# Experts on tokens sorted by expert, instead of all four experts on every token

## What was changed

The experts layer is now two stages. In the first (routing), ten slots handle the eight units of 512 tokens: norm, transpose, gate and one-hot as before; then PE turns one-hot counts into a place for each token within its expert's region, and POOL sends each row (its 128 normed channels, its 128 residual channels and its token number, 1028 bytes) to that place in DRAM, four transfers of 128 rows by index list for each unit. Seventeen small DVE steps then work out, for 19 tiles of 256 rows, which expert each has and at which row it starts. The regions begin with rows that carry a token number out of range.

In the second stage each tile is loaded by SP from DRAM at a row read from a register, ACT copies its expert's weights (128 x 1024 floats) and biases to a fixed buffer, PE transposes the rows and runs four matmuls of 256 columns to the hidden layer and eight back, DVE adds the residual, and POOL sends 256 rows to their token numbers in DRAM in two transfers. There are four input buffers; a tile's load waits until the rows of the tile four before it have landed. The first experts layer goes through a tensor in DRAM, from which X is loaded again; the last one sends its rows to the output. Both stages are written out without a loop.

```diff
+TOKENS = NB * T
+TR = 256
+REGION = TR + TOKENS
+NTILE = TOKENS // TR + NE - 1
+RW = 2 * C + 1
+U32 = mybir.dt.uint32
...
-        HID = [q[:, :].bitcast(F32).rearrange("p (c t) -> p c t", c=HC) for q in q_tiles[0:2]]
+        k32 = [k[:, :].bitcast(F32) for k in k_tiles]
+        HID = [q[:, :].bitcast(F32)[:, 0:HC * TR].rearrange("p (c t) -> p c t", c=HC) for q in q_tiles[0:2]]
+        WC = [k32[1][:, 0:2 * DH], k32[1][:, 2 * DH:], k32[2][:, 0:2 * DH]]
+        b1c = sb("b1c", [P, 3, HC])
+        b2c = sb("b2c", [3, 3, 2 * C], BF16)
+        RES = k32[2][:, 2 * DH:].rearrange("p (r t c) -> p r t c", r=4, t=2)
+        ROWS = PR[:, :, :].rearrange("p a t -> p (a t)")[:, 0:8 * RW]
+        SRC = ROWS.rearrange("p (m t c) -> p m t c", m=2, t=4)
+        SRC_ID = ROWS.bitcast(U32).rearrange("p (m t c) -> p m t c", m=2, t=4)
+        IN = ROWS.rearrange("p (r t c) -> p r t c", r=4, t=2)
+        IN_ID = ROWS.bitcast(U32).rearrange("p (r t c) -> p r t c", r=4, t=2)
+        OHS = sb("OHS", [P, 2, 16])
+        ohsum = sb("ohsum", [P, NE])
...
+        tile_u = sb("tile_u", [P, 2, NTILE], U32)
...
+        rows_dram = nc.dram_tensor("rows_dram", (NE * REGION, RW), F32).ap()
+        x_mid = nc.dram_tensor("x_mid", (TOKENS, C), F32).ap()
...
-            pool.tensor_tensor(X[:, e_cols(b)], X[:, e_cols(b)], X1[:, e_cols(b)], ALU.add).then_inc(S["e_acc"], 1)
         def dve_e_norm(dve, b):
             dve.wait_ge(S["e_rstd"], b.n * 4 + 4)
-            wait(dve, S["e_xT"], b.n)
+            wait(dve, r_sent[b.m], b.use * 64)
             for t in range(4):
-                dve.tensor_scalar(XN[:, t * P:(t + 1) * P], X1[:, e_cols(b, t)], rs[:, 3, t:t + 1], None,
+                dve.tensor_scalar(SRC[:, b.m, t, 0:C], X1[:, e_cols(b, t)], rs[:, 3, t:t + 1], None,
                                   ALU.mult).then_inc(S["e_normed"], 1)
+        def dve_e_src(dve, b):
+            dve.tensor_tensor(SRC[:, b.m, :, C:2 * C], X[:, e_cols(b)].rearrange("p (t c) -> p t c", t=4),
+                              X1[:, e_cols(b)].rearrange("p (t c) -> p t c", t=4), ALU.add).then_inc(S["r_src"], 1)
+            dve.tensor_copy(SRC_ID[:, b.m, :, 2 * C], W["c_ids"][:, b.x * 4:b.x * 4 + 4]).then_inc(S["r_src"], 1)
         def pe_e_T(pe, b):
             pe.wait_ge(S["e_normed"], b.n * 4 + 4)
             wait(pe, S["e_hT"], b.n)
             for t in range(4):
-                mm = pe.transpose(bank[6][:, t * P:(t + 1) * P], XN[:, t * P:(t + 1) * P], ident[:, :])
+                mm = pe.transpose(bank[6][:, t * P:(t + 1) * P], SRC[:, b.m, t, 0:C], ident[:, :])
...
+        def dve_e_sums(dve, b):
+            s, v = S["r_sums"], b.n * 2
+            dve.wait_ge(S["e_route"], b.n * 6 + 6)
+            if b.x == 0:
+                wait(dve, S["r_counts"], b.layer)
+                dve.tensor_copy(OHS[:, 0, :], W["c_table"][:, BASE]).then_inc(S["r_first"], 1)
+                dve.wait_ge(S["r_first"], b.layer + 1)
+            dve.tensor_reduce(ohsum[:, :], OH[:, b.m, :].rearrange("p (t e) -> p e t", e=NE), AX.X,
+                              ALU.add).then_inc(s, 1)
+            dve.wait_ge(s, v + 1)
+            dve.tensor_tensor(grp(OHS[:, 1 - b.m, :]), grp(OHS[:, b.m, :]),
+                              ohsum[:, :].unsqueeze(1).broadcast_to([P, 4, NE]), ALU.add).then_inc(s, 1)
+        def pe_e_rank(pe, b):
+            pe.wait_ge(S["e_route"], b.n * 6 + 6)
+            pe.wait_ge(S["r_first"], b.layer + 1)
+            wait(pe, S["r_sums"], b.n * 2)
+            wait(pe, S["r_place"], b.n * 3)
+            dst, oh = bank[RANK_BANK], OH[:, b.m, :]
+            pe.matmul(dst[:, 0:16], W["c_upto"][:, 0:P], oh, start=True, stop=False, skip_group_check=True)
+            for t in range(1, 4):
+                pe.matmul(dst[:, t * NE:16], ones[:, :], oh[:, 0:16 - t * NE], start=False, stop=False,
+                          skip_group_check=True)
+            pe.matmul(dst[:, 0:16], ones[:, :], OHS[:, b.m, :], start=False, stop=True,
+                      skip_group_check=True).then_inc(S["r_rank"], 1)
+        def dve_e_place(dve, b):
+            s, v = S["r_place"], b.n * 3
+            dve.wait_ge(S["r_rank"], b.n + 1)
+            dve.tensor_tensor(place[:, 0:16], bank[RANK_BANK][:, 0:16], OH[:, b.m, :], ALU.mult).then_inc(s, 1)
+            dve.wait_ge(s, v + 1)
+            dve.tensor_reduce(place[:, 16:20], grp(place[:, 0:16]), AX.X, ALU.add).then_inc(s, 1)
+            dve.wait_ge(s, v + 2)
+            dve.tensor_copy(place_u[:, b.m, :], place[:, 16:20]).then_inc(s, 1)
+        def pool_e_send(pool, b):
+            pool.wait_ge(S["e_normed"], b.n * 4 + 4)
+            pool.wait_ge(S["r_src"], b.n * 2 + 2)
+            pool.wait_ge(S["r_place"], b.n * 3 + 3)
+            settle(pool)
+            for t in range(4):
+                pool.indirect_dma_start(rows_dram[:, :], bass.IndirectOffsetOnAxis(place_u[:, b.m, t:t + 1], 0),
+                                        SRC[:, b.m, t, :], None).then_inc(r_sent[b.m], 16)
+        def pe_e_counts(pe, f):
+            pe.wait_ge(S["r_sums"], (f + 1) * NU * 2)
+            pe.wait_ge(S["r_place"], (f + 1) * NU * 3)
+            pe.matmul(bank[RANK_BANK][:, 0:NE], ones[:, :], OHS[:, 0, 0:NE], start=True,
+                      stop=True).then_inc(S["r_counts"], 1)
+        def dve_e_table(dve, f):
+            s, c = S["r_table"], W["c_table"]
+            counts, tiles, cum, before_e, top = (tab[:, i, :] for i in range(5))
+            v = [f * TABLE_STEPS]
+            def then(ins):
+                ins.then_inc(s, 1)
+                v[0] += 1
+                dve.wait_ge(s, v[0])
...
+            then(dve.tensor_copy(tile_u[:, 0, :], tile_f[:, 0, :]))
+            then(dve.tensor_copy(tile_u[:, 1, :], tile_f[:, 1, :]))
+        def sp_e_pads(sp, f):
+            if f > 0:
+                return
+            for e in range(NE):
+                sp.dma_start(rows_dram[e * REGION:e * REGION + TR, :].rearrange("(t p) c -> p t c", p=P),
+                             W["c_pad"][:, :].unsqueeze(1).broadcast_to([P, 2, RW])).then_inc(S["r_pads"], 16)
+        def sp_t_load(sp, f, j):
+            n = f * NTILE + j
+            if j == 0:
+                sp.wait_ge(S["r_table"], (f + 1) * TABLE_STEPS)
+                sp.wait_ge(S["r_pads"], 16 * NE)
+                for m in range(2):
+                    sp.wait_ge(r_sent[m], (f + 1) * NU // 2 * 64)
+            wait(sp, t_sent[n % 4], n // 4 * 32)
+            settle(sp)
+            row = sp.value_load(tile_u[0:1, 0, j:j + 1], min_val=0, max_val=NE * REGION - TR)
+            sp.dma_start(IN[:, n % 4, :, :],
+                         rows_dram[bass.ds(row, TR), :].rearrange("(t p) c -> p t c", p=P)).then_inc(t_in[n % 4], 16)
+        def act_t_weights(act, f, j):
+            n = f * NTILE + j
+            if j == 0:
+                act.wait_ge(S["r_table"], (f + 1) * TABLE_STEPS)
+            e = act.value_load(tile_u[0:1, 1, j:j + 1], min_val=0, max_val=NE - 1)
+            wait(act, S["t_y"], n - 2)
+            act.activation(WC[n % 3], W["e_w12"][:, bass.ds(e * 2 * DH, 2 * DH)], ACT.Copy).then_inc(S["t_w"], 1)
+            act.activation(b1c[:, n % 3, :], W["e_b1"][:, bass.ds(e * HC, HC)], ACT.Copy).then_inc(S["t_w"], 1)
+            act.activation(b2c[:, n % 3, :], b2_rows[:, bass.ds(e * 4 * C, 2 * C)], ACT.Copy).then_inc(S["t_w"], 1)
+        def pe_t_T(pe, f, j):
+            n = f * NTILE + j
+            pe.wait_ge(t_in[n % 4], (n // 4 + 1) * 16)
+            wait(pe, S["t_hT"], n - 1)
+            for t in range(2):
+                mm = pe.transpose(bank[T_BANKS[n % 2]][:, t * P:(t + 1) * P], IN[:, n % 4, t, 0:C], ident[:, :])
+            mm.then_inc(S["t_T"], 1)
+        def act_t_hT(act, f, j):
+            n = f * NTILE + j
+            act.wait_ge(S["t_T"], n + 1)
+            wait(act, S["t_hid"], (n - 1) * HC)
+            act.activation(HT[:, n % 2, 0:TR], bank[T_BANKS[n % 2]][:, 0:TR], ACT.Identity,
+                           scale=W["cols"][:, 1:2]).then_inc(S["t_hT"], 1)
+        def hid_place(n, i):
+            return bank[HID_BANKS[n % 2][i // 2]][:, i % 2 * TR:(i % 2 + 1) * TR]
+        def pe_t_hid(pe, f, j):
+            n = f * NTILE + j
+            pe.wait_ge(S["t_hT"], n + 1)
+            pe.wait_ge(S["t_w"], n * 3 + 3)
+            wait(pe, S["t_act"], (n - 1) * 2)
+            wait(pe, S["t_dve"], (n - 1) * 2)
             for i in range(HC):
...
+                pe.matmul(hid_place(n, i), WC[n % 3][:, i * P:(i + 1) * P], HT[:, n % 2, 0:TR],
+                          start=True, stop=True).then_inc(S["t_hid"], 1)
+        def act_t_relu(act, f, j):
+            n = f * NTILE + j
+            act.wait_ge(S["t_hid"], n * HC + 2)
+            wait(act, S["t_y"], n - 1)
+            for i in (0, 1):
+                act.activation(HID[n % 2][:, i, :], hid_place(n, i), ACT.Relu,
+                               bias=b1c[:, n % 3, i:i + 1]).then_inc(S["t_act"], 1)
+        def dve_t_relu(dve, f, j):
```

(230 more changed lines are left out.)

## The computation

```python
def moe(x, gate_w, gate_b, W1, b1, W2, b2):        # 4 experts, D_HIDDEN = 512
    logits = x @ gate_w.T + gate_b
    top = jnp.argmax(logits, axis=-1)
    onehot = jax.nn.one_hot(top, N_EXPERTS, dtype=x.dtype)
    h = jax.nn.relu(jnp.einsum('btd,ehd->bteh', x, W1) + b1)
    y = jnp.einsum('bteh,edh->bted', h, W2) + b2
    return jnp.einsum('bted,bte->btd', y, onehot)
x = x + mla_attention(rmsnorm(x, norm1_w), Wq, Wdkv, Wuk, Wuv, Wo, ln_g, ln_b)
x = x + moe(rmsnorm(x, norm2_w), gate_w, gate_b, W1, b1, W2, b2)
```

## The kernel as it stood

| what | value |
|---|---|
| median of 3 runs | 1758.54 us (1753.82 to 1760.87) |
| the profiled execution, its own time | 1755.22 us |
| its span | 1753.4 us |
| busy: PE, PEld, DVE, ACT, POOL | 1570.6, 1101.6, 1077.2, 718.4, 463.3 us |
| PE hidden-layer matmuls (L1091) | 512 records, 233.1 us |
| PE matmuls back (L1116) | 2048 records, 245.7 us |
| first and last start of L1091 | 681.7 and 1739.3 us; none in between from about 930 to 1497 |
| issue to landing of SP's transfers of 64 KB, 128 KB, 256 KB | 2.0 to 2.8 us |
| one transfer issued by SP, time on its queue | 0.84 us |

### Profiler output for the unedited kernel

One profiled execution on the slowest core, in us unless ns is written; L12 is line 12 of the kernel. 1 busy time (PEld: TensorE's weight loads), 2 busy tenths in 40 slices (PEclk: granted clock), 3 DMA queues, 4 the chain that ended last, 5 costly groups with the idle time before them and its releaser, 6 DMA issues. The chain is left out here.

```text
span 1753.4 us, 39556 instructions
## 1 busy us (share of the span) xinstructions
PE 1570.6 (90%) x12752; PEld 1101.6 (63%) x12752; DVE 1077.2 (61%) x2655; ACT 718.4 (41%) x1538; POOL 463.3 (26%) x963
## 2 busy tenths in 40 slices
PE   2698898899999997999997998938999998999998
PEld 1465566567777764766765666625777775667666
DVE  1666566688888863344434888827888883443442
ACT  1255455555555552121123666612555555121211
POOL 4111112233333311222212333342333320222221
PEclk7689899999999998999998999967999999899999
DMA  7443434433333310000000000003333330000000
GB/s 208 109 116 111 113 109 113 118 98 91 95 90 93 89 60 1 1 1 0 0 0 1 2 1 0 0 17 93 91 96 89 93 87 25 7 7 6 12 6 13
DMA packets 105564, 99.19 MB, mean 57 GB/s; under 512 B 41193, under 2 KB 90089, under 8 KB 105196
## 3 DMA queue, kind: packets, MB, share of 16 engines
q1 hardware_dynamic: 75868, 90.30, 18.1%
q10 hardware_dynamic: 29584, 7.47, 2.0%
HBM read 69.29 MB, written 27.26 MB: 55 GB/s over the span
## 5 line engine op out<-in xcount | busy, mean ns | idle before, releaser
L590 ACT ACTIVATE PR<-bank 128x512 f32<-128x512 f32 x576 | 337.0, 595 | 277.2 <-PE bank L692 133.2
L414 DVE TENSOR_REDUCE NM<-bank 128x2 f32<-128x512 f32 x384 | 256.4, 684 | 59.8 <-PE bank L692 57.6
L688 PE MATMUL bank<-w_c_masks,w_c_identb 128*128 128x256 bf16 x768 | 217.4, 283 | 42.1 <-DMA k_tile<-k_dram 37.5
L1116 PE MATMUL bank<-w_e_w,q_tile 128*128 128x128 f32 x2048 | 245.7, 278 | 0.0
L1103 ACT ACTIVATE q_tile<-bank,w_e_b 128x512 f32<-128x512 f32 x128 | 88.0, 688 | 384.4 <-PE bank L1091 384.4
L1116 PEld LDWEIGHTS bank<-w_e_w,q_tile 128*128 128x128 f32 x2048 | 233.5, 192 | 14.5 <-issue 14.5
L1091 PE MATMUL bank<-HT,w_e_w 128*128 128x512 f32 x512 | 233.1, 604 | 0.0
L1128 DVE TENSOR_TENSOR YE<-bank,OH 128x512 f32<-128x512 f32 x64 | 44.3, 692 | 221.5 <-PE bank L1116 221.5
L1139 POOL TENSOR_TENSOR X<-X,YE 128x512 f32 (+1 forms) x64 | 81.1, 1267 | 372.6 <-DVE YE L1128 372.6
L417 DVE TENSOR_REDUCE NM<-bank 128x4 f32<-128x512 f32 x192 | 132.0, 688 | 63.3 <-PE bank L698 63.2
L756 PE MATMUL bank<-PR,VP 128*32 128x256 f32 (+1 forms) x3072 | 170.2, 341 | 0.0
(11 more groups left out here) (186 smaller groups left out, 2461.7 us busy)
## 6 DMA issues: line engine op xcount, KB each, us to landing
q_tile<-q_dram SPq DMA_DIRECT2D x96, 288.0 KB
k_tile<-k_dram SPq DMA_DIRECT2D x288, 96.0 KB
q_dram<-parts SPq DMA_DIRECT2D x144, 64.0 KB, 2.0
k_dram<-parts SPq DMA_DIRECT2D x144, 64.0 KB, 2.6
a_dram<-QKVG ACTq DMA_DIRECT2D x16, 384.0 KB, 4.9
RT<-a_dram SPq DMA_DIRECT2D x48, 128.0 KB, 2.8
w_e_w<-e_w SPq DMA_DIRECT2D x2, 1024.0 KB, 6.1
out<-X SPq DMA_DIRECT2D x8, 256.0 KB, 2.3
```

What stands on the lines that cost most here:

```text
L414: dve.tensor_reduce(NM[:, b.m, h:h + 3:2, 1], src[:, :].rearrange("p (h k) -> p h k", h=2), AX.X, ALU.max, negate=True).then_inc(S["score_ ...
L590: act.activation(PR[:, u % PR_RING, :], bank[ST_BANK[u % 2]][:, :], ACT.Exp, scale=SCALE).then_inc(S["exps_done"], 1)
L688: pe.matmul(dst[:, :].rearrange("p (h t) -> p h t", h=2)[:, :, full * P:(full + 1) * P], identb[:, :], mask[:, 0:2, :], start=True, stop=F ...
L1116: mm = pe.matmul(dst[:, t * P:(t + 1) * P], HID[e % 2][:, i, t * P:(t + 1) * P], W["e_w2"][:, c * P:(c + 1) * P], start=False, stop=(i == ...
```

## Expected

Two buffer rings through POOL and DRAM, not PE, were to bound the new stages: routing 124 us, tiles 133, start, tail and reload 15, so 272 us against 265 each, giving 1775 us, range 1690 to 1890.

## Timing with the edit

The edit saved 4.2% of the run time.

The changed kernel takes 1682.9 us (median; 1678.5 to 1690.4) against 1759.0 us before, a ratio of 0.958 (95% interval 0.956 to 0.961): 76 us faster. The forecast was 1775 us, slower. The profiled execution is the slowest of the four (1690.4 us), so its span shows some 65 us of the 76.

What follows compares the result with a forecast made beforehand.

Steps and rivals of the forecast that it cites:

- the two rings: New experts stages: buffers going through POOL and DRAM, in routing (124 us) and in the tiles (133 us), set the time.
- the direction: Whole kernel: 1775 us, about 15 us slower; chances 0.40 faster, 0.07 the same, 0.53 slower.
- PE bounds the stage before: Experts stages before the change: PE busy in all 240 us of a stretch at full clock, with four experts' matmuls.
- A tile needs about 4.1 us of PE: Tiles of 256 rows: half of 3.44 and of 3.77 us, with transpose and bias; 78 us for 19 tiles.
- A send by index list: POOL's sends: price taken between SP's 0.84 us of issue and POOL's add of 1.27, nearer the latter.
- the strongest way to a faster kernel: POOL's sends: at 0.85 us each, 70 a stage save 29 us, twice, giving about 1715 us.
- A routing slot is 15 us: Routing: norm, one-hot, statistics, POOL's root, four sends and a landing make a slot; about 124 us with shorter end slots.
- A tile takes 7 us: Tiles: 8.9 us from y to the transpose four tiles on, less 1.7 of hidden matmuls; 133 us in all.
- the 8.9 us of the sum: Tiles: add 0.6, two sends 2.5, landing 2.3, register load and issue 0.7, load 2.8.
- PE's idle time in every slot: New stages: PE idles in every slot; such pauses were seen at clock 0.50, which keeps it from being faster.
- the sum of each ring: New stages: step times added up to 15 us a routing slot and 7 us a tile.
- the norm's price: Routing slot: DVE's norm of a unit put at 4 x 0.53 us.

## Afterwards

### Why the two rings were right and the direction wrong

The main cause. The experts stage before was bounded by PE's matmuls for four experts: PE was busy in 240 of 240 us of the last stage at clock 1.00, and with three of the four experts left out (and the stage written without a loop) the kernel took 1504 us in a single execution, where the kernel before took 1762 beside it. Sorting cuts the experts' matmuls from 479 us of records (233.1 to the hidden layer, 245.7 back) to 173 (82.3 and 90.6) in the two stages together, 306 us less, and 76 us of that arrive at the end. Much of the rest went into two round trips through POOL and DRAM with too few buffers. In such a trip a buffer is sent, its rows land, the buffer is filled again and sent again. With four buffers of outgoing rows instead of two in routing the kernel took 1623.5 us, with eight input buffers instead of four for the tiles 1626.0 us, with both 1556.3 us, against 1682.9 us. That is 127 us. What is left, some 100 us, no run takes apart. The trace names what it lies in: routing comes first, with PE at clock 0.50, then the first load, then the tiles.

Point by point:

- "PE bounds the stage before." Right.
- "A tile needs about 4.1 us of PE." Right: 4.13 us where nothing else holds it.
- "Two rings of buffers through POOL and DRAM set the time." Right, and shown by lengthening each one alone.
- "A send by index list costs between 0.84 and 1.27 us, nearer the latter." Right: 0.96 to 0.98 us and 0.30 us to the next. That it fell so near is luck in part, since neither of the two prices was that of such a send. And a cheaper send, named as the strongest way to a faster kernel, is not why it is faster.
- "A routing slot is 15 us, routing 124 us." Too long: 12.6 us and 103 us (1457.0 to the last landing at 1560.3). By the chain of waits, the norm was put at 4 x 0.53 = 2.1 us and takes 1.0 to 1.2. Four sends of 1.27 and then 2.3 for landing make 7.4 us, but landing runs from the start of a send, so the last send was counted twice: three intervals (3.8 to 3.9 us) and one landing (2.4 to 2.7) make 6.4 to 6.6. The statistics take 1.4 instead of 1.9, the one-hot steps 1.1 instead of 1.3, and POOL's root 2.5 with the gap behind it instead of 2.3.
- "A tile takes 7 us, 148 us with start, tail and reload." Too long: 5.8 us a tile, and 128 us from the last landing of routing to the end (1560.3 to 1688.6). Two errors worked against each other. The trip was taken to carry one tile; it carries two, because PE runs the transpose of a tile before y, the matmuls back, of the tile two before it. And the trip is longer than the 8.9 us of the sum: 12.7 us in the chain of the last stage (1612.86 to 1625.56), with transpose, bias and y (4.2 us there) and 0.9 us before POOL's first send, none of which the sum had. The second send was counted twice here too, 1.3 us too much. That 7 came as near to 5.8 as it did is luck.
- "PE's idle time in every slot keeps the clock low, and that keeps the kernel from being faster." Partly. The clock was 0.50 in all of routing, but there PE is not on the chain of waits, and the slot fell to 7.7 us at the same clock with four buffers. In the tiles it was 0.87 to 0.90, and y took up to 3.3 us instead of 2.0 in a trip; with eight buffers the clock was 1.00.

The step that failed is thus the sum of each ring: the double count of the last send and the norm's price in routing, the number of tiles in a trip and what the trip holds in the tiles. The sums came out 16 to 21% above what was measured. The forecast was 272 us a stage against 265, a difference of 7 us between two numbers of which one had an error of 41: the measured stage is 231. A forecast whose sign rests on that should have had a range reaching lower than 1690 as well.

The norm's price of 0.53 us was a mean, and the trace had held the right one. Instructions of this line in the kernel before (ns min/median/max):

```profile
L1040 DVE TENSOR_SCALAR XN<-X,rs x64: 272/274/1289, 676.1 to 1693.1; 128x128 f32 x48, 128x128 f32<-128x128 f32 x16
```

The median is 274 ns. One in a unit took up to 1289 ns, beside POOL's add X+X1, 1.27 us long, that started with it (timeline of the kernel before, POOL and DVE):

```profile
676.01 1.26 POOL L1034 TENSOR_TENSOR X<-X 128x512 f32<-128x512 f32 x1
676.08 1.87 DVE L1040 TENSOR_SCALAR XN<-X,rs 128x128 f32<-128x128 f32 x4 [2.43 <-POOL rs L1033]
```

The change moves this add to DVE, where it takes 0.68 us, and the four norms then take 0.87 us together. That POOL's add is what held DVE up is read from the two lines starting together, not from a run of its own. A second DVE line of the kernel before shows the same: a one-hot step (L1075), 0.17 us at its shortest, took 0.99 us when it met another add of POOL and ended with it (1512.15 and 1512.13 us). A relu from PSUM (L1101) that started during such an add kept its 0.75 us. The Trainium skill, in "GPSIMD Engine Reference", Key points, says that GpSimd shares its SBUF interfaces with VectorE and contends with some DVE instructions; the trace agrees (1289 ns beside the add, 274 ns without).

The double count has its rule too. The Trainium skill, in "Perfetto Trace Analysis", section "DMA Instruction — SWDGE (GPSIMD)", says that the profiled end of such an instruction is the end of descriptor generation, not of the data's movement. The trace agrees: 0.96 us on POOL, 2.6 us from its start to landing in routing (2.4 to 3.5), 2.3 us in the tiles. So the landing time holds the instruction, and the two are not added.

### What to carry to other kernels

When a change swaps compute for a round trip through DRAM, write the ring of buffers out as one chain: who frees the buffer, who loads it, how many tiles one trip carries, and what stands before each step in its engine's order. Count each transfer once, from its issue to its landing. Give the ring enough buffers that the time of a trip, divided by the tiles it carries, is less than the busiest engine's time for a tile; here going from 2 to 4 and from 4 to 8 buffers was worth 127 us. Take the price of an instruction from its median and ask what ran beside the slow ones, above all when the change moves that neighbour away. And when two large sums are nearly equal, the sign is open: their difference is known no better than the worse of the two.

### What was new of the hardware

- A scatter of 128 rows by index list costs POOL 0.96 us with rows of 1028 bytes and 0.98 us with rows of 512 bytes: between these two the size of the row hardly matters. The next one starts 0.30 us later, and the rows have landed 2.6 and 2.3 us after its start.
- With three of four experts left out, PE paused for nearly 4 us in each unit, ran at a mean granted clock of 0.70 over the stretch, and its 32 matmul records back took 6.42 us instead of 3.77. So work removed from a full PE gave back less than its time. In the changed kernel with eight input buffers, where PE was busy in 70.4 of 73 us, the clock was 1.00.
